# A two-layer graph network on Trainium2: the inputs laid out ahead of the kernel in place of transposes on the chip

## The chip, the cores and the metric

The kernel runs on one core of one Trainium2 chip. The time is the device time of one execution in microseconds. Engines are called PE (TensorE, the matrix engine), DVE (VectorE), ACT (ScalarE), POOL (GpSimd) and SP (SyncE, which issues most transfers). Arithmetic on the host before and after the launch is not part of the time.

## The reference

There are N = 12500 nodes with F = 96 features, and E = 400000 edges with D = 32 attributes, sorted by their target `dst`. Two layers are computed:

```python
msg  = relu(x[src] + edge_attr @ We + be)
aggr = segment_sum(msg, dst)                        # over the edges
h = relu((x + aggr) @ W1 + b1) @ W2 + b2
h = relu(batchnorm(h, over nodes) * gamma + beta)
x1 = layernorm(x + h)

norm = deg_inv_sqrt[src] * deg_inv_sqrt[dst]        # edges and self-loops
for _ in range(2): g = segment_sum(norm * g[src], dst)   # from g = x1
out = layernorm(x1 + g)
```

## The kernel before

**Tiles.** The nodes are cut into 98 windows of 128, and the edges into 625 "supers" of 640 edges (G = 5 chunks of 128). Five supers (RING) make a turn, and 125 turns (TURNS) are phase 1, a hardware loop on every engine. Each super has one of 5 slots s for its buffers.

**The prologue** loads `dst` and `src` as 125 rows of 3200 (`raw`), and DVE casts both to f32 (L936), reduces and checks them (L940 to L961) and casts constants (to L968). PE turns them into columns of one chunk each (transposes at L529, 50 of them); DVE takes these into `src_all` and `dst_all`, 50 copies at L975. PE transposes 50 more (L536), which ACT copies at L777. DVE adds the bias `be` to x (L981), SP stores the sum to DRAM as `xb_scratch` (L382), and DVE goes on with the flat order of the edges from L993 on (counting of pairs, tables of window numbers for each engine). SP stores counts of pairs and loads them back spread over all partitions.

**A super of phase 1.** POOL issues 5 indirect transfers (L513), each of which gathers 128 rows of `xb_scratch` by `idx` into `rows`; it waits until the buffer is free (`rows_free`, set by DVE's L1214). SP loads the edge attributes, 80 KB (`load_ea`, L394). PE transposes them (`turn_ea`, L588 and L589), ACT copies the result to `eaT` (`take`, L767 and L768), and PE multiplies by the weights (`embed`: L598 with `We4`, We four times as diagonal blocks, 384 columns, and L600, 96 columns). DVE adds rows and product (`combine`, L1214), ACT applies relu (L821). DVE makes one-hot rows of the targets (L1168), with which PE sums the messages by node (L561); DVE adds the sums to `agg` (L1185). Beside it run three "visits" a super, in which the dense counts of (target, source) pairs that the hops need are built: one-hots on DVE (L1155, L1157) and on ACT (`low_rows`, L797 to L801), products on PE (L626, L633), copies on ACT (L811), stores by SP (L404, L408). The work is written so that DVE starts super k + 1 (L1168, L1214, visits) before it adds super k (L1185), and PE and ACT run `turn_ea` and `take` two supers ahead, behind the visits of the current one.

**The turn's control.** At the start of a turn each engine reads its words of window numbers (L333, TENSOR_LOAD) and unpacks them into registers. The branches and the loop's jump (L1245 on DVE) are instructions too.

**Behind phase 1** come the two products with a batchnorm and the first layernorm (`add_h` and what follows), whose result is stored as `x1_scratch` and `g0_scratch`; then two hops, each of dense windows on PE (L725, from the stored counts) and of turns with gathers from `g_scratch`. Each hop has a DVE loop at L1374 that takes dense windows and a turn at a time; the loop's code is in the program once for each hop. The end loads x1 again (L465), adds, normalizes and stores `out`.

The order on each engine is that of the text of its block. Waits are on semaphores. The engines' queues that matter here are SP's, one in order for all its loads and stores, and POOL's.

Of the kernel before, what the change touches and what calls it, by code (L numbers as in the profile page):

```python
# [36 lines left out]
P = 128  # L37
# [3 lines left out]
def gnn_kernel(nc, x, src, dst, ea, We, be, W1, b1, W2, b2, gamma, beta, out):  # L41
    N, F = x.shape
    E, D = ea.shape
# [9 lines left out]
    assert E % (SUPER * RING) == 0 and ROWS <= P and 4 * D == P and F * G <= 512  # L53
# [32 lines left out]
    x1_dram = nc.dram_tensor("x1_scratch", (WINDOWS * P, F), F32, kind="Internal").ap()  # L86
    xb_dram = nc.dram_tensor("xb_scratch", (WINDOWS * P, F), F32, kind="Internal").ap()
# [5 lines left out]
    with ExitStack() as ctx:  # L93
# [9 lines left out]
        eaT_ps = bank[0]  # L103
# [43 lines left out]
        raw = {n: wide[0:ROWS, i * RING * SUPER:(i + 1) * RING * SUPER].bitcast(I32) for i, n in enumerate(("src", "dst"))}  # L147
        flt = {n: wide[0:ROWS, (2 + i) * RING * SUPER:(3 + i) * RING * SUPER] for i, n in enumerate(("src", "dst"))}
# [29 lines left out]
        be_all = sb("be_all", [P, F])  # L178
        We4 = sb("We4", [P, 4 * F])
# [5 lines left out]
        ea_sb = sb("ea_sb", [P, RING, G * D])  # L185
        eaT = sb("eaT", [P, 2 * P])
# [26 lines left out]
        before_sub = agg[:, 0:SUBS + 1]  # L213
# [13 lines left out]
        s_xb = sem("s_xb")  # L227
# [12 lines left out]
        flat_turned = sem("flat_turned")  # L240
        flat_taken = sem("flat_taken")
# [15 lines left out]
        idx_turned = sem("idx_turned")  # L257
# [5 lines left out]
        ea_turned = sem("ea_turned")  # L263
        eaT_taken = sem("eaT_taken")
# [90 lines left out]
        def _(sp):  # L355
            for n, t in (("src", src), ("dst", dst)):
                sp.dma_start(raw[n], t.rearrange("(r e) -> r e", r=ROWS)).then_inc(s_raw, 16)
            sp.dma_start(nxt_i[0:ROWS - 1, :], dst[RING * SUPER:].rearrange("(r e) -> r e", e=RING * SUPER)[:, 0:1],
                         allow_slow_non_contiguous=True).then_inc(s_nxt, 16)
            sp.dma_start(nxt_i[ROWS - 1:ROWS, :], dst[E - 1:E].rearrange("(a e) -> a e", a=1)).then_inc(s_nxt, 16)  # L360
            sp.wait_ge(s_xz, 1)
            sp.dma_start(xs3[:, 0:WINDOWS - 1, :], nodes(x[0:N - TAIL, :])).then_inc(s_x, 16)
            sp.dma_start(xs3[0:TAIL, WINDOWS - 1, :], x[N - TAIL:N, :]).then_inc(s_x, 16)
            sp.dma_start(be_all[:, :], be.rearrange("(a f) -> a f", a=1).to_broadcast([P, F])).then_inc(s_x, 16)
            sp.wait_ge(s_wz, 1)
            for j in range(4):
                sp.dma_start(We4[j * D:(j + 1) * D, j * F:(j + 1) * F], We).then_inc(s_w, 16)
# [13 lines left out]
            sp.wait_ge(s_xb, 1)  # L381
            sp.dma_start(nodes(xb_dram), agg3[:, :, 0:F]).then_inc(s_tab, 16)  # L382
# [5 lines left out]
            sp.wait_ge(s_tab, 16)  # L388
            sp.dma_start(before_sub, cnt_dram[0:SUBS + 1].rearrange("(a n) -> a n", a=1).to_broadcast([P, SUBS + 1])
                         ).then_inc(s_cntd, 16)  # L390
            ea_v = ea.rearrange("(k p g) d -> k p (g d)", p=P, g=G)
            sp_to = sp.alloc_register("sp_to")

            def load_ea(t, s):  # L394
                return sp.dma_start(ea_sb[:, s, :], ea_v[bass.ds(t * RING + s, 1), :, :].rearrange("k p e -> (k p) e")
                                    ).then_inc(ea_in[s], 16)
# [23 lines left out]
            for s in range(RING):  # L420
                load_ea(0, s)
            sp.wait_ge(s_vis, VIS)
            with sp.Fori(0, TURNS - 1) as t:
                turn(t, False)
            turn(TURNS - 1, True)

            def store_norm(i, nw):
# [3 lines left out]
                sp.dma_start(nodes(x1_dram)[:, bass.ds(i * NORM, nw), :], step_windows(xs, F, i, nw)).then_inc(s_x1, 16)  # L431
# [39 lines left out]
            sp.wait_ge(s_out, 16 * (NORMS + 2))  # L471

        @block.gpsimd
        def _(pool):
            nc.gpsimd.memset(xs3[:, WINDOWS - 1, :], 0.0).then_inc(s_xz, 1)
            nc.gpsimd.memset(We4[:, :], 0.0).then_inc(s_wz, 1)
# [19 lines left out]
            pool.wait_ge(s_vis, 1)  # L496
            nc.gpsimd.memset(agg[:, :], 0.0).then_inc(s_zero, 1)

            pool.wait_ge(idx_taken, 2 * RING * G + 1)
            for p in range(3):  # L500
# [3 lines left out]
                table = [xb_dram, *g_dram][p]  # L504

                pool.wait_ge(s_tab, 16 * (1 + p * (NORMS + 1)))
# [12 lines left out]
        def _(pe):  # L519
            pe.wait_ge(s_const, 12)  # L520
            pe.wait_ge(s_flt, 2)
            for b in range(RING):
                for g in range(G):

                    if b:
                        pe.wait_ge(idx_taken, 2 * ((b - 1) * G + g + 1))
                    for i, n in enumerate(("src", "dst")):
# [915 lines left out]
```

## Time and profile before

| | us |
|---|---|
| median of 3 runs | 8933.7 |
| fastest, slowest of them | 8908.7, 8937.17 |
| span of the profiled execution | 8938.0 |
| time of the profiled execution beside its span | not listed apart; at least the span |
| prologue, to the first L1168 | 0 to 147.25 |
| phase 1, to the last L1185 | 147.25 to 4513.99 |
| products, norms and first layernorm | to about 4680 |
| two hops | to about 8831 |
| second layernorm and output | to 8938 |

All times in rows are microseconds from the start of the span, unless marked ns. An engine's busy time leaves out its register, branch and semaphore instructions; "[7.50 <-issue]" behind an instruction means that the engine was idle for 7.50 us before it, and that no semaphore released it. [...] DVE and its sequencer DVEq (registers, branches, table loads) are listed apart.

### The profile page before, as it was taken

To read this page: it belongs to the slowest core of one execution; us is meant where nothing else is said; L and a number is where in the kernel's file an instruction comes from. 1 tells how busy PE (TensorE), PEld (TensorE's weight loads), DVE (VectorE), ACT (ScalarE), POOL (GpSimd) and SP (SyncE) were. 2 spreads that over 40 slices of the span, in tenths; PEclk is the share of its full clock that TensorE was granted. 3 is DMA by queue.
4 is the path that set the end of the run, shared out by engine and by line. 5 is a ranking of instruction groups with operands and counts; after the bars stand their busy time and mean duration, and the time that the engine had idled before them with its cause. 6 is when DMAs were issued, how large, how long until landed. Compare 5 with 4: busy or idle time off the path is not lost. (4 is left out here: it accounts for less than half of the span.)

```text
span 8938.0 us, 181807 instructions
## 1 busy us (share of the span) xinstructions
PE 7452.5 (83%) x36037; PEld 6160.8 (69%) x36038; DVE 3917.5 (44%) x11728; ACT 2265.8 (25%) x5781; POOL 5804.6 (65%) x5896
## 2 busy tenths in 40 slices
PE   4777777777777777777749999999998999999995
PEld 2444444444444445444529999999998999999995
DVE  6666666666666666666671122222221122222224
ACT  2555555455544544444430000000000000000000
POOL 3777777677777767776704477677774477666772
PEclk7888888788888878888875556566665575555665
DMA  3233333333333433444423334333434343343433
GB/s 85 63 74 80 87 89 91 91 97 99 100 99 100 104 102 103 104 105 104 106 75 139 139 122 136 121 130 129 134 124 137 129 144 129 122 136 123 138 123 86
DMA packets 649684, 982.65 MB, mean 110 GB/s; under 512 B 200713, under 2 KB 538652, under 8 KB 632781
## 3 DMA queue, kind: packets, MB, share of 16 engines
q1 hardware_dynamic: 448180, 682.09, 22.2%
q0 software_dynamic: 188000, 289.14, 15.1%
q14 instruction: 755, 6.18, 0.2%
q10 hardware_dynamic: 12722, 4.80, 0.2%
q8 instruction: 27, 0.44, 0.0%
HBM read 751.67 MB, written 223.87 MB: 109 GB/s over the span
## 5 line engine op out<-in xcount | busy, mean ns | idle before, releaser
L513 POOL DMA_INDIRECT rows<-xb_scratch,idx x3125 | 3095.8, 991 | 1264.2 <-issue 900.0
L513 POOL DMA_INDIRECT rows<-g_scratch,idx x2750 | 2697.0, 981 | 1621.8 <-issue 974.1
L725 PE MATMUL count_ps<-xs,wide 128*128 128x96 f32 x12152 | 2774.0, 414 | 138.9 <-DVE agg L1350 85.3
L725 PEld LDWEIGHTS count_ps<-xs,wide 128*128 128x128 f32 x12152 | 2718.3, 314 | 152.8 <-issue 98.6
L1168 DVE SCALAR_TENSOR_TENSOR hot<-dst_all,base,node 128x640 f32<-128x640 f32 x1405 | 1222.4, 883 | 1444.3 <-issue 1440.4
L1185 DVE TENSOR_TENSOR agg<-agg,bank 128x97 f32 (+3 forms) x1175 | 321.3, 273 | 3022.9 <-PE bank L561 2926.2
L633 PE MATMUL count_ps<-wide 128*128 128x392 bf16 x3750 | 1113.5, 385 | 399.7 <-DVE wide L1157 371.0
L561 PE MATMUL bank<-rows,hot 128*128 128x96 f32 x6820 | 1441.2, 395 | 0.4 <-DMA rows<-g_scratch,idx 0.4
L1157 DVE TENSOR_SCALAR wide<-wide,sub_base 128x392 bf16<-128x392 f16 x3750 | 1378.5, 389 | 22.1 <-PE count_ps L633 13.8
L561 PEld LDWEIGHTS bank<-rows,hot 128*128 128x128 f32 x6820 | 1380.7, 306 | 1.3 <-issue 0.8
L811 ACT COPY wide<-count_ps 128x392 f32 x1875 | 903.2, 482 | 1788.2 <-PE count_ps L633 1651.6
L561 PE MATMUL bank<-msg,hot 128*128 128x97 f32 x7220 | 1238.2, 315 | 0.0
L561 PEld LDWEIGHTS bank<-msg,hot 128*128 128x128 f32 x7220 | 1135.5, 226 | 131.7 <-issue 56.2
L889 ACT ACTIVATE lroot<-lmv,eps 128x8 f32<-128x8 f32 x26 | 7.8, 301 | 4320.5 <-DVE lmv L1309 4320.5
L626 PEld LDWEIGHTS count_ps<-zero_b 128*128 128x128 bf16 x1875 | 205.0, 109 | 1238.8 <-issue 1190.1
L626 PE MATMUL count_ps<-zero_b 128*128 128x1 bf16 x1875 | 341.4, 182 | 626.9 <-ACT wide L811 351.3
L1155 DVE TENSOR_SCALAR wide<-wide 128x128 bf16<-128x128 f16 x2500 | 697.0, 279 | 0.9 <-issue 0.4
L598 PE MATMUL bank<-We,eaT 128*128 128x384 f32 x1250 | 640.0, 600 | 13.6 <-ACT eaT L768 12.8
L633 PEld LDWEIGHTS count_ps<-wide 128*128 128x128 bf16 x3750 | 236.9, 103 | 502.6 <-issue 413.9
L1214 DVE TENSOR_TENSOR msg<-rows,bank 128x480 f32<-128x480 f32 x625 | 407.8, 652 | 380.9 <-PE bank L600 379.0
L797 ACT ACTIVATE wide<-node,wide 128x128 bf16<-128x128 f32 x1250 | 433.5, 394 | 36.2 <-issue 17.4
L600 PEld LDWEIGHTS bank<-We,eaT 32*128 32x128 f32 x1250 | 219.8, 219 | 263.6 <-issue 263.6
(174 smaller groups left out, 3047.8 us busy)
## 6 DMA issues: line engine op xcount, KB each, us to landing
wide<-counts_scratch SPq DMA_DIRECT2D x124, 3136.0 KB
counts_scratch<-wide SPq DMA_DIRECT2D x992, 196.0 KB
ea_sb<-in_edge_attr_dram SPq DMA_DIRECT2D x625, 80.0 KB
rows<-xb_scratch,idx POOLq DMA_INDIRECT x3125
rows<-g_scratch,idx POOLq DMA_INDIRECT x2750
counts_scratch<-wide SPq DMA_DIRECT2D x883, 0.8 KB
g_scratch<-agg SPq DMA_DIRECT2D x24, 384.0 KB, 3.0
xb_scratch<-agg SPq DMA_DIRECT2D x1, 4704.0 KB, 19.8
```

What stands on the lines that cost most here:

```text
L513: pool.indirect_dma_start(rows[:, s, g * F:(g + 1) * F], None, table, bass.IndirectOffsetOnAxis(ap=idx[:, s * G + g:s * G + g + 1], axis=0 ...
L561: mm = nc.tensor.matmul(seg_ps[s % 2][:, at:at + width], rows_of[s][:, g, :], rhs(g), start=(g == 0), stop=(g == G - 1))
L598: nc.tensor.matmul(emb_ps[s % 2][:, 0:4 * F], eaT[:, 0:P], We4[:, :], start=True, stop=True)
L626: nc.tensor.matmul(count_ps[:, bass.ds(opened, 1)], zero_b[:, :], zero_b[:, 0:1], start=True, stop=False, skip_group_check=True)
L633: mm = nc.tensor.matmul(count_ps[:, bass.ds(to, SUBW)], low_hot[:, at * P:(at + 1) * P], key_hot[:, at * SUBW:(at + 1) * SUBW], start=Fals ...
L725: mm = nc.tensor.matmul(bank[5][:, 0:F], blocks[half][:, :, i], xs3[:, v, :], start=(v == 0), stop=(v == WINDOWS - 1))
L797: sq = nc.scalar.activation(low_hot[:, at * P:(at + 1) * P], node[:, :], ACT.Square, bias=src_c[:, bass.ds(chunk + c, 1)])
L811: nc.scalar.copy(stage_a[:, slot, :, :].rearrange("p h (d v) -> p h d v", d=SUBN), count_ps[:, bass.ds(at, SUBW)].rearrange("p (d h v) -> ...
L1155: nc.vector.tensor_scalar(low_hot[:, at * P:(at + 1) * P], key_no[:, 0:P], src_c[:, bass.ds(chunk + c, 1)], 0.0, ALU.add, ALU.is_equal)
L1157: th = nc.vector.tensor_scalar(key_hot[:, at * SUBW:(at + 1) * SUBW], key_no, sub_base[:, bass.ds(wb, 1)], dst_c[:, bass.ds(chunk + c, 1)] ...
L1168: return nc.vector.scalar_tensor_tensor(out=rows_of[s], in0=d, scalar=base[:, bass.ds(w, 1)], in1=node[:, :].unsqueeze(1).to_broadcast([P, ...
L1214: nc.vector.tensor_tensor(msg3[s][:, :, 0:F], rows[:, s, :].rearrange("p (g f) -> p g f", f=F), emb_ps[s % 2][:, 0:G * F].rearrange("p (g ...
```

## The change

The host now passes `x_tiles` (x as 128 partitions of 98 windows), `dst_rows` and `dst_next` (the 125 rows, and the element behind each), `src_tiles` and `dst_tiles` (a column a chunk) and `ea_tiles` (the attributes of each super, transposed, 160 rows of 128). The output is written as tiles and put in order on the host.

- All transposes of inputs on the chip go: 100 in the prologue with the 50 DVE and 50 ACT copies behind them, and per super the 2 of `turn_ea` with the 2 copies of `take`. `src` is no longer loaded and cast as rows.
- `be` goes into the product. `ea_sb` gets a row of ones (set once), `We3` and `We2` have 3 and 2 diagonal blocks of We and a last row of `be`. The product's columns are 288 and 192 where they were 384 and 96. L981, `be_all` and `xb_scratch` with its store and its wait go, and POOL gathers in phase 1 from `x` itself.
- `load_ea` is two transfers (96 and 64 rows of 512 bytes) in place of one (128 rows of 640 bytes). The first five supers are loaded ahead of the counts of pairs.
- x is loaded into `xs` at the start of phase 1, on SP's queue, ahead of the stores of counts of the first turn. DVE waits for it ahead of the first product behind phase 1.
- The checks' scratch and the counts' spread copy lie in `xs` in place of `agg`, and POOL clears `agg` earlier. x1 is stored and loaded, and out stored, as contiguous pieces per partition.

```diff
-            for n, t in (("src", src), ("dst", dst)):
-                sp.dma_start(raw[n], t.rearrange("(r e) -> r e", r=ROWS)).then_inc(s_raw, 16)
...
+            sp.dma_start(dst_raw[0:SPREAD, :], dst_rows[0:SPREAD, :]).then_inc(s_raw, 16)
+            sp.dma_start(dst_raw[SPREAD:ROWS, :], dst_rows[SPREAD:ROWS, :]).then_inc(s_raw, 16)
+            sp.dma_start(src_all[:, :].bitcast(I32), src_tiles).then_inc(s_tiles, 16)
+            sp.dma_start(dst_ci[:, 0:CHUNKS], dst_tiles).then_inc(s_tiles, 16)
...
+                sp.dma_start(ea_sb[0:3 * D, s, 0:P], ea_tiles[bass.ds(t * RING + s, 1), 0:3 * D, :].rearrange("k r p -> (k r) p")
+                             ).then_inc(ea_in[s], 16)
+                sp.dma_start(ea_sb[0:2 * D, s, P:2 * P], ea_tiles[bass.ds(t * RING + s, 1), 3 * D:5 * D, :].rearrange("k r p -> (k r) p")
+                             ).then_inc(ea_in[s], 16)
...
-                        sp.wait_ge(ea_turned, t * RING + (RING + s + 1))
+                        sp.wait_ge(embedded, t * RING + (s + 2))
                         load_ea(t + 1, s)
...
             sp.wait_ge(s_vis, VIS)
+            sp.dma_start(xs[:, :], x_tiles).then_inc(s_x, 16)
             with sp.Fori(0, TURNS - 1) as t:
...
-                table = [xb_dram, *g_dram][p]
+                table = [x, *g_dram][p]
...
-            def turn_ea(t, s):
-
-                k = t * RING + s
-                pe.wait_ge(ea_in[s], t * 16 + 16)
-
-                pe.wait_ge(eaT_taken, k + 1)
-                nc.tensor.transpose(eaT_ps[:, 0:P], ea_sb[:, s, 0:P], ident[:, :])
-                nc.tensor.transpose(eaT_ps[0:D, P:2 * P], ea_sb[:, s, P:P + D], ident[:, :]).then_inc(ea_turned, 1)
...
-                    pe.wait_ge(eaT_taken, k + 2)
+                    pe.wait_ge(ea_in[s], t * 32 + 32)
...
-                    nc.tensor.matmul(emb_ps[s % 2][:, 0:4 * F], eaT[:, 0:P], We4[:, :], start=True, stop=True)
+                    nc.tensor.matmul(emb_ps[s % 2][:, 0:3 * F], ea_sb[0:3 * D + 1, s, 0:P], We3[0:3 * D + 1, :], start=True, stop=True)
                 else:
-                    nc.tensor.matmul(emb_ps[s % 2][:, 4 * F:5 * F], eaT[0:D, P:2 * P], We4[0:D, 0:F],
+                    nc.tensor.matmul(emb_ps[s % 2][:, 3 * F:5 * F], ea_sb[0:2 * D + 1, s, P:2 * P], We2[0:2 * D + 1, :],
                                      start=True, stop=True).then_inc(embedded, 1)
...
-            def take(t, s):
-                k = t * RING + s
-
-                act.wait_ge(embedded, k + 1)
-                act.wait_ge(ea_turned, k + RING + 1)
-                nc.scalar.copy(eaT[:, 0:P], eaT_ps[:, 0:P])
-                nc.scalar.copy(eaT[0:D, P:2 * P], eaT_ps[0:D, P:2 * P]).then_inc(eaT_taken, 1)
...
-            for n in ("dst", "src"):
-                nc.vector.tensor_copy(flt[n], raw[n]).then_inc(s_flt, 1)
+            nc.vector.tensor_copy(dst_flt, dst_raw).then_inc(s_flt, 1)
...
-            nc.vector.tensor_tensor(agg3[:, :, 0:F], xs3, be_all[:, :].unsqueeze(1).to_broadcast([P, WINDOWS, F]),
-                                    ALU.add).then_inc(s_xb, 1)
```

On DVE, between the last cast of constants and the check's sum (`okay`), the program before has, with 50 rows of L975 of which the first two stand here:

```order
L968 CAST spare<-spare_i 125x15
L975 CAST src_all<-bank 128x125
L975 COPY dst_all<-bank 128x125
...
L978 COPY idx<-src_all 128x25
L981 TENSOR_TENSOR agg<-xs,be_all 128x98x96
L984 TENSOR_SCALAR okay<-bank 128x1
L993 CAST hot<-wide 128x3125
L994 TENSOR_SCALAR wide<-wide 128x3125
```

and the changed program, in the same place:

```order
L906 CAST spare<-spare_i 125x15
L907 CAST dst_all<-wide 128x3125
L909 TENSOR_SCALAR okay<-bank 128x1
L916 TENSOR_SCALAR wide<-src_all 128x3125
```

The 50 copies and L981 are gone, the copy to `idx` has moved ahead of the casts, and one cast makes `dst_all`. In all, 52 fewer DVE instructions stand ahead of the loop of phase 1; the loop itself (from L1245 before, L1166 now, with L333, now L328, as its first load) has the same instructions as before.

On ACT, between the last visit of a super and the rows of the next, the program before has:

```order
L351 ISA
L811 COPY wide<-count_ps 128x392
L765 REGISTER_ALU
L766 REGISTER_ALU
L767 COPY eaT<-bank 128x128
L768 COPY eaT<-bank 32x128
L351 REGISTER_ALU x2
L351 ISA
L797 ISA
L797 ACTIVATE wide<-node,wide 128x128
```

and now:

```order
L346 ISA
L755 COPY wide<-count_ps 128x392
L346 REGISTER_ALU x2
L346 ISA
L741 ISA
L741 ACTIVATE wide<-node,wide 128x128
```

The two copies and the waits for PE's transposes in front of them are gone; L741 follows the visit's copy at once. On PE the pair L588 and L589 is gone from the same place behind the segment products.

## Rows read from the trace of the kernel before

**Rows 1.** The page, costliest groups: the two kinds of gathers on POOL.
```profile
L513 POOL DMA_INDIRECT rows<-xb_scratch,idx x3125 | 3095.8, 991 | 1264.2 <-issue 900.0
L513 POOL DMA_INDIRECT rows<-g_scratch,idx x2750 | 2697.0, 981 | 1621.8 <-issue 974.1
```

**Rows 2.** Tile xb_scratch: POOL's gathers of phase 1, POOL's wait, the store's landing.
```profile
L513 POOL DMA_INDIRECT rows<-xb_scratch,idx x3125: 938/944/1595, 124.8 to 4483.7; - x196
...
  DVE msg L1214: 364.2, 178
...
DMA to landing us min/median/max: 19.8/19.8/19.8
```

**Rows 3.** Windows of phase 1 and of the second hop: busy us (instructions), clock, DMA share, GB/s.
```profile
400.00:4400.00 4000.00, 3049.66 (x15190) 1928.38 (x15190) 2550.77 (x8086) 2001.07 (x5137) 2827.28 (x2857) 0.83 0.38 96
...
7260.00:8825.00 1565.00, 1533.13 (x7325) 1528.20 (x7325) 334.03 (x762) 0.00 (x0) 1100.13 (x1124) 0.61 0.38 126
```

**Rows 4.** Waits of DVE in 0 to 4500: total us, times, longest us.
```profile
DVE hot L1168 <- issue: 1063.5, 250, 8.4
DVE msg L1214 <- PE bank L600: 377.1, 413, 2.2
```

**Rows 5.** Timeline of DVE in one turn: its one-hots of the 1st, 2nd and 4th super.
```profile
2405.71 0.88 DVE L1168 SCALAR_TENSOR_TENSOR hot<-dst_all,base,node 128x640 f32<-128x640 f32 x1 [7.50 <-issue]
...
2410.24 0.88 DVE L1168 SCALAR_TENSOR_TENSOR hot<-dst_all,base,node 128x640 f32<-128x640 f32 x1
...
2420.55 0.88 DVE L1168 SCALAR_TENSOR_TENSOR hot<-dst_all,base,node 128x640 f32<-128x640 f32 x1
```

**Rows 6.** Lines L1245 and L333 at that turn's jump.
```profile
L1245 DVEq COMPARE_BRANCH  x1: 56/56/56, 2398.1 to 2398.1; - x1
L1245 DVEq FUSED_REGOPS  x1: 63/63/63, 2401.9 to 2401.9; - x1
...
L333 DVEq TENSOR_LOAD <-tab_dve x1: 2100/2100/2100, 2402.0 to 2402.0; - x1
```

**Rows 7.** Queue of instruction fetches: packets, MB; 400:4400, then 4463:4466 behind the loop.
```profile
q14 instruction: 570, 4.67, 0.4%
...
q14 instruction: 1, 0.01, 0.8%
```

**Rows 8.** Timeline of DVE at the first L1168 behind the jump, L1374, each hop.
```profile
5231.83 0.89 DVE L1168 SCALAR_TENSOR_TENSOR hot<-dst_all,base,node 128x640 f32<-128x640 f32 x1 [2.44 <-issue]
...
7254.82 0.88 DVE L1168 SCALAR_TENSOR_TENSOR hot<-dst_all,base,node 128x640 f32<-128x640 f32 x1 [8.32 <-issue]
```

**Rows 9.** Timeline of all engines: ACT and PE between two supers of phase 1.
```profile
2520.64 0.48 ACT L811 COPY wide<-count_ps 128x392 f32 x1 [1.14 <-PE count_ps L633]
...
2521.26 0.27 ACT L767 COPY eaT<-bank 128x128 f32<-128x128 f32 x1
...
2521.70 0.69 ACT L797 ACTIVATE wide<-node,wide 128x128 bf16<-128x128 f32 x2
```

**Rows 10.** Timeline of DVE ahead of the first turn.
```profile
37.85 3.56 DVE L936 CAST wide<-wide 125x3200 f32<-125x3200 int32 x2 [34.25 <-DMA wide<-in_dst_dram]
...
57.11 0.37 DVE L975 CAST src_all<-bank 128x125 uint32<-128x125 f32 x1
...
69.58 9.95 DVE L981 TENSOR_TENSOR agg<-xs,be_all 128x9408 f32<-128x9408 f32 x1
...
80.06 1.79 DVE L993 CAST hot<-wide 128x3125 f32<-128x3125 int32 x1 [0.46 <-ACT wide L777]
...
147.25 0.89 DVE L1168 SCALAR_TENSOR_TENSOR hot<-dst_all,base,node 128x640 f32<-128x640 f32 x1 [4.72 <-issue]
```

**Rows 11.** Timeline of DVE: the last add of phase 1.
```profile
4513.99 0.26 DVE L1185 TENSOR_TENSOR agg<-agg,bank 128x97 f32 x1 [4.58 <-PE bank L561]
```

**Rows 12.** Waits of SP's queue in 100 to 4500.
```profile
SPq L305 <- ACT wide L811: 1842.6, 1806, 9.1
```

**Rows 13.** Timeline of SP at the start of the output stage.
```profile
8831.74 8.51 SPq L465 DMA_DIRECT2D xs<-x_scratch  x5
```

More of the change, by code:

```diff
@@ L38, with gnn_kernel @@
 EPS = 1e-5
-def gnn_kernel(nc, x, src, dst, ea, We, be, W1, b1, W2, b2, gamma, beta, out):
+def gnn_kernel(nc, x, x_tiles, dst_rows, dst_next, src_tiles, dst_tiles, ea_tiles, We, be, W1, b1, W2, b2, gamma, beta, out):
     N, F = x.shape
-    E, D = ea.shape
+    E, D = dst_rows.shape[0] * dst_rows.shape[1], We.shape[0]
     WINDOWS = -(-N // P)
@@ L52, in gnn_kernel @@
     ROWS = SUPERS // RING
-    assert E % (SUPER * RING) == 0 and ROWS <= P and 4 * D == P and F * G <= 512
+    assert E % (SUPER * RING) == 0 and ROWS <= P and 4 * D == P and F * G <= 512 and G == 5
+    SPREAD = ROWS // 16 * 16
+    WEIGHTS = 16 * (5 * 2 + 2 + 4)
     FD = F + 1
@@ L146, in gnn_kernel @@
         wide = sb("wide", [P, 4 * RING * SUPER])
-        raw = {n: wide[0:ROWS, i * RING * SUPER:(i + 1) * RING * SUPER].bitcast(I32) for i, n in enumerate(("src", "dst"))}
-        flt = {n: wide[0:ROWS, (2 + i) * RING * SUPER:(3 + i) * RING * SUPER] for i, n in enumerate(("src", "dst"))}
+        dst_raw = wide[0:ROWS, 2 * RING * SUPER:3 * RING * SUPER].bitcast(I32)
+        dst_flt = wide[0:ROWS, 3 * RING * SUPER:4 * RING * SUPER]
         h2T = wide[0:F, 0:WINDOWS * P]
@@ L520, in _ @@
             pe.wait_ge(s_const, 12)
[L521 to L527, printed above, removed]
-                        v = flt[n][:, b * SUPER:(b + 1) * SUPER].rearrange("r (q g) -> r g q", g=G)[:, g, :]
-                        nc.tensor.transpose(bank[g][:, i * P:i * P + ROWS], v, ident[0:ROWS, 0:ROWS]).then_inc(idx_turned, 1)
-            for c in range(RING * G):
-                if c >= 3:
-                    pe.wait_ge(flat_taken, 2 * (c - 2))
-                for i, n in enumerate(("src", "dst")):
-                    nc.tensor.transpose(bank[5 + c % 3][:, i * P:i * P + ROWS], flt[n][:, c * P:(c + 1) * P],
-                                        ident[0:ROWS, 0:ROWS]).then_inc(flat_turned, 1)
             pe.wait_ge(s_chk, 6)
-            pe.wait_ge(idx_taken, 2 * RING * G)
             nc.tensor.matmul(bank[0][:, 0:1], ones[0:ROWS, :], check2[:, 0:1], start=True, stop=True).then_inc(s_tot, 1)
@@ L654, in turn @@
                             between=lambda: visit(t, s, 2, (codes >> 6) & 7))
-                    if s < RING - 2 or not last:
-                        turn_ea(*following[2])
             with pe.Fori(0, TURNS - 1) as t:
@@ L828, in turn @@
                         take_counts(t, s, i, (row[s] >> (10 * i)) & 1)
-                    if s < RING - 2 or not last:
-                        take(t + (s + 2) // RING, (s + 2) % RING)
                     if s < RING - 1 or not last:
@@ L839, in _ @@
                 low_rows(0, 0, i, word)
-            take(0, 1)
             with act.Fori(0, TURNS - 1) as t:
@@ L1432 @@
     arrays, args = {}, []
+    laid_out = _laid_out(_np, **{name: _np.asarray(a) for name, a in inputs.items()})
     for name in _INS:
-        a = _np.ascontiguousarray(inputs[name])
+        a = _np.ascontiguousarray(laid_out[name])
         arrays[f"in_{name}_dram"] = a
@@ L1441 @@
     r = _run(nc, [arrays], core_ids=[0])
-    return r.results[0]["out_0_dram"]
+    tiles = _np.asarray(r.results[0]["out_0_dram"]).reshape(_P, _WINDOWS, _FEATURES)
+    return tiles.transpose(1, 0, 2).reshape(_WINDOWS * _P, _FEATURES)[0:_NODES]
```

152 lines of the change are left out of this document (62 added, 90 removed).

## The prediction

> **What bounds the kernel now.** I read the page first, and in it the costliest groups: POOL's 3125 gathers of phase 1 cost 3095.8 us, and 900.0 us more pass between them as issue [rows 1]. That is (3095.8 + 900.0) / 3125 = 1.279 us a gather and, with 25 in a turn, 31.97 us: what POOL needs for a turn if nothing holds it up. Phase 1 lasts from DVE's first one-hot at 147.25 to its last add at 4513.99 [rows 10, 11], which is 34.93 us for each of 125 turns. So POOL waits some 3 us a turn, and the tile view says for whom: 364.2 us in all for DVE's L1214, which frees the rows' buffers [rows 2]. The windows show nothing full in phase 1: in 4000 us PE is busy 3050, DVE 2551, ACT 2001, POOL 2827; in the second hop PE is busy 1533 of 1565 [rows 3]. The hops are bound by PE's dense windows, which the change doesn't touch. The question is thus what holds DVE back, and how far POOL's 31.97 lies below it.
>
> The waits of DVE have one large row: L1168 behind "issue", 1063.5 us, 8.5 a turn [rows 4]. The timeline puts nearly all of it at one place in a turn: the first one-hot comes after 7.50 us of idleness, while the super behind it then takes only 4.53 (2405.71 to 2410.24) and the two behind that 10.31, or 5.2 each [rows 5]. Inside those 7.50 us the loop's jump is issued at 2398.1 and the loop's first instruction runs at 2401.9: 3.8 us in which DVE waits for no semaphore. Then comes the load of the table, 2.1 us, and some 1.7 us of registers [rows 6]. The instruction queue tells what the 3.8 us are: 570 packets of 8192 bytes in 4000 us, or 114.5 turns, so 5 a turn [rows 7]. The code of the loop is fetched anew every turn.
>
> **Whether it is still fetched after the change.** A piece of 8192 bytes would be 128 instructions, and the straight code behind the loop bears this out: single packets [rows 7] come where DVE has reached its instructions 710, 837, 972 and 1094 (counted in the built program, in which a row of the listing may be several), so the borders lie near 62 + 128j. The loop L1245 is the instructions 269 to 591, across the borders 318, 446 and 574: four pieces. The hops' loop L1374 is a second witness: it is in the program twice. At 1519 to 1851 it touches three pieces, and L1168 behind the jump waits 2.44 us; at 2217 to 2549 it touches four, and the wait is 8.32 [rows 8]. The change takes 52 DVE instructions from ahead of the loop, which shifts it to 217 to 539: borders 318 and 446, three pieces. So I expect the fetch at the jump to end, for a reason that the change doesn't name. The table's load and the registers stay. In the hops the first copy moves to 1468 to 1800, four pieces, and would stall; PE's 98% share hides it as it hides the second copy's now.
>
> [...]
>
> **The start.** DVE now waits until 37.85 for `dst` and `src` [rows 10]. The new loads are 4.7 MB in tiles; as a store of the same size landed in 19.8 us [rows 2], I take 23 (bounds 20 and 33: the old one came at 37.85 with 3.1 MB and x in flight beside it). From there: one cast in place of two, 1.8 (half of 3.56); from the end of the casts at 41.4 to 57.11 the same 15.7; then one cast as L993, 1.8, in place of 50 copies, L981 (9.95) and their waits, which last to 81.85; and from there to the first one-hot the same 65.4 [rows 10]. With 0.2 for the copy to `idx` that is 23 + 0.2 + 1.8 + 15.7 + 1.8 + 65.4 = 107.9 in place of 147.25: **−39**, between −29 and −42. PE's and ACT's 100 transposes and 50 copies lie beside DVE's and go with them. POOL's first 25 gathers need only `idx` and are done long before. The counts' loads and stores in the 65.4 stay.
>
> **A turn.** On ACT the visit's copy ends at 2521.12, `take` runs from 2521.26, and L797 begins at 2521.70 [rows 9]. Without the two copies L797 starts 0.58 earlier, less some 0.1 because a product of 97 rows and 288 columns now stands where 384 stood and 192 where 96 stood; the total of columns is 480 before and after. PE's next visit needs ACT's copies, so about 0.5 us comes off in the supers in which this chain leads, three of five as I read the turn [rows 5]: 1.7 a turn (bounds 0 and 2.5). DVE's wait for L600, 377.1 us [rows 4], is part of this chain and the larger part of what goes. DVE's side of a turn becomes 34.93 − 3.8 − 1.7 = 29.4. That is below POOL's 31.97, so **POOL becomes the bound**, and what DVE saves beyond 3 us is lost. I take 32.2 for a turn: POOL's own pitch and a little for the late turns, in which more supers have two windows.
>
> Then the end of phase 1 follows from POOL. Its 26th gather can go when the first L1214 is done, near 109; the other 124 turns take 124 x 32.2 = 3993; the last add follows the last gather by about 10 (landing, L1214, relu, sums; now 30, since POOL is ahead of DVE by up to a ring). 109 + 3993 + 10 = 4112 where 4514 stands [rows 11]: **−402**. Of this 39 are the start, some 340 the turns and 20 the lag.
>
> **Small terms.** SP has one more transfer a super; it waits 1842.6 us in phase 1 [rows 12], and 625 issues of some 0.4 us hide in that. If that cover were gone, it would cost 2 us a turn. x's load of 4.7 MB now stands on SP's queue ahead of the first turn's stores of counts and attributes: by the store's 19.8 us [rows 2], between 0 and 8 after what the visits' buffers absorb, I take **+5**. At the end SP's 5 first issues of x1 take 8.51 us [rows 13]; contiguous pieces should take **−3** (bounds 0 and −6). The wait for x ahead of the products is long past.
>
> **Sum.** −402 + 5 − 3 = −400 against the profiled execution's span of 8938.0, that is 8538. The median of the runs is 8933.7, 4 below the span, within their spread of 28. I say **8540**.
>
> **Rivals.**
> A, as above. With no wait of POOL at all (31.97) and the start at its best it is 8500; with DVE's late turns at 32.6 and a slow start, 8605.
> B, the fetch stays, because what decides it is not three pieces against four, or the borders lie otherwise than I reckon. For it: two loops are few witnesses, and a loop of 322 instructions stays one of 322. Against it: the same code with and without a stall [rows 8]. DVE bounds, with 34.93 − 1.7 = 33.2: 108 + 125 x 33.2 = 4258, −256, and with the small terms 8684.
> C, the fetch goes but PE and ACT, which have caught up under it so far, take its place as the wait, and `take` was hidden: for it speaks the short super behind the jump, 4.53 against 5.2 [rows 5]. A turn of 34.6 gives 108 + 4325 = 4433, −81, 8859.
> D, slower: POOL is the bound, and gathers from `x` itself are dearer than those from a scratch tensor. No row shows a gather from an input. The point from which it decides is where 109 + 3100p + 10 = 4514, p = 1.418 us a gather against 1.279. At 0.16 more a gather, p = 1.44, the end is at 4583 and the time 9009. Against it: gathers from `g_scratch` and from `xb_scratch` cost 981 and 991 ns [rows 1], though their contents and places differ. The longest single gather is 1595 ns [rows 2].
> E, the first loads come no earlier and the turns don't move: within 27 us of 8934.
>
> **Chances.** A 0.72, B 0.18, C 0.05, D 0.03, E 0.02. About 0.3% (27 us) is what a measurement of this kernel tells from no change. A, B and C lie beyond it: faster 0.95, same 0.02, slower 0.03. The range reaches from A's best, with a few us for a pitch below 1.279, to the middle of B: 8490 to 8690. It leaves out half of B, C, D and E.
>
> **What would show it.** Step by step in the new profile: no gap of 3.8 us at the jump of L1166, and its L1076 to one-hot idleness near 3.7 instead of 7.5; instruction packets in phase 1 near none; POOL's waits for DVE small, and now DVE waiting for the gathers' landing; POOL busy and issue together 32 us a turn; the first one-hot near 108, the last add near 4112; hops as long as before. Wrong would be: a first one-hot after 118 (the loads), packets still at 5 a turn (B), DVE waiting for PE's embed as before (C), or gathers above 1.0 us (D).

## The result and the profile after

The changed kernel takes 8603.1 us (median of 4 runs, 8574.3 to 8624.4), the kernel before 8921.2 (4 runs, 8901.4 to 8937.2). The ratio is 0.9643, 95% interval 0.9599 to 0.9687. The profiled execution has a span of 8608.0. The forecast was 8540 with a range of 8490 to 8690: the time lies inside, 63 us above the number.

From the page of the changed kernel, the span, the queue of instruction fetches (packets, MB, share) and the two groups of gathers, which answer to [rows 1]:

```profile
span 8608.0 us, 178485 instructions
...
q14 instruction: 259, 2.12, 0.1%
...
L507 POOL DMA_INDIRECT rows<-in_x_dram,idx x3125 | 3135.6, 1003 | 1005.9 <-issue 958.3
L507 POOL DMA_INDIRECT rows<-g_scratch,idx x2750 | 2698.1, 981 | 1622.6 <-issue 785.3
```

From the tile view of `rows` in 0 to 4300: the gathers of phase 1 with minimum, median and longest time and first and last start; POOL's wait for DVE, which answers to [rows 2]; and, new, DVE's wait for the gathers:

```profile
L507 POOL DMA_INDIRECT rows<-in_x_dram,idx x3125: 939/944/5004, 19.5 to 4152.9; - x196
...
  DVE msg L1135: 47.6, 3
...
  DVE idx L1058: 592.3, 392
```

The windows of phase 1 and of the two hops (busy us and instructions of PE, weight loads, DVE, ACT, POOL; clock as a share of full speed, DMA share, GB/s), beside [rows 3]:

```profile
400.00:4100.00 3700.00, 2860.21 (x13981) 2139.93 (x13980) 2537.04 (x8031) 1767.15 (x3969) 2835.97 (x2836) 0.75 0.40 102
4332.90:6426.00 2093.10, 2013.31 (x9517) 2003.19 (x9517) 406.76 (x922) 0.00 (x0) 1357.46 (x1375) 0.59 0.38 128
6452.00:8501.30 2049.30, 1988.75 (x9517) 1981.51 (x9517) 404.60 (x921) 0.00 (x0) 1340.62 (x1375) 0.62 0.39 131
```

Waits of DVE, 0 to 4500 (total us, times, longest), beside [rows 4]:

```profile
DVE hot L1089 <- issue: 596.0, 252, 4.7
DVE idx L1058 <- DMA rows<-in_x_dram,idx: 592.3, 392, 3.0
...
DVE msg L1135 <- PE bank L566: 55.3, 79, 1.0
```

The jump of the phase 1 loop in one turn, and the first one-hot behind it, beside [rows 5, 6]:

```profile
L1166 DVEq COMPARE_BRANCH  x1: 66/66/66, 2405.4 to 2405.4; - x1
L1166 DVEq FUSED_REGOPS  x1: 63/63/63, 2405.7 to 2405.7; - x1
...
2409.61 0.88 DVE L1089 SCALAR_TENSOR_TENSOR hot<-dst_all,base,node 128x640 f32<-128x640 f32 x1 [3.87 <-issue]
```

The start, the end of phase 1, POOL's 26th gather and the loads of x1, beside [rows 10, 11, 13]:

```profile
18.27 1.82 DVE L875 CAST wide<-wide 125x3200 f32<-125x3200 int32 x1
...
102.46 0.88 DVE L1089 SCALAR_TENSOR_TENSOR hot<-dst_all,base,node 128x640 f32<-128x640 f32 x1 [4.75 <-issue]
...
4163.99 0.26 DVE L1106 TENSOR_TENSOR agg<-agg,bank 128x97 f32 x1 [4.51 <-PE bank L536]
...
104.79 0.94 POOL L507 DMA_INDIRECT rows<-in_x_dram,idx  x1 [45.94 <-DVE msg L1135]
...
L460 SPq DMA_DIRECT2D xs<-x_scratch x13: 342/342/357, 8502.8 to 8526.9; - x13
```

The reading: the roles in phase 1 have changed. POOL waited 364 us for DVE's L1214; it now waits 48, of which 45.9 are the one wait at the start. DVE waits 592 us for gathers. The jump is issued at 2405.4 and the loop begins at 2405.7, where 3.8 us lay between; the one-hot behind it waits 3.87 instead of 7.50, which is the load of the table (L328, 2.15 us at 2405.8) and the registers. In 400:4100 the queue of instruction fetches has no packet at all. A gather's pitch is (4152.9 − 104.79) / 3099 = 1.306 us, or 32.66 us for 25. Phase 1 is (4163.99 − 102.46) / 125 = 32.49 a turn, POOL's.

By stretch, against the span before of 8938.0:

| | before | after | forecast of the difference | measured |
|---|---|---|---|---|
| first one-hot | 147.25 | 102.46 | −39 | −45 |
| last add of phase 1 | 4513.99 | 4163.99 | −402, the start among it | −350, the start among it |
| first load of x1 behind the hops | 8831.74 | 8502.8 | −397, x's load (+5) among it | −329 |
| end | 8938.0 | 8608.0 | −400 | −330 |

So phase 1 gave 52 us less than forecast, and the hops, forecast as unchanged, took 21 back: hop 1 grew by 28.6 us (2064.5 to 2093.1), and hop 2 shrank by 7.3 (2056.6 to 2049.3).

### The profile page after: what moved, and what is told of

Same layout as the page of the kernel before. It is cut to its first block and busy times, and to the rows that moved or that the text cites. A ratio compares the mean times of both kernels' runs of the same rounds, so it can differ in the third digit from the quotient of the medians.

```text
span 8608.0 us, 178485 instructions
## 1 busy us (share of the span) xinstructions
PE 7227.8 (84%) x34687; PEld 6377.8 (74%) x34688; DVE 3893.9 (45%) x11678; ACT 2010.6 (23%) x4481; POOL 5845.5 (68%) x5896
## 5 line engine op out<-in xcount | busy, mean ns | idle before, releaser
L507 POOL DMA_INDIRECT rows<-in_x_dram,idx x3125 | 3135.6, 1003 | 1005.9 <-issue 958.3
L598 PE MATMUL count_ps<-wide 128*128 128x392 bf16 x3750 | 1220.5, 417 | 466.2 <-DVE wide L1078 442.3
L536 PE MATMUL bank<-rows,hot 128*128 128x96 f32 x6820 | 1423.8, 391 | 26.9 <-issue 26.0
L536 PEld LDWEIGHTS bank<-msg,hot 128*128 128x128 f32 x7220 | 1362.4, 256 | 77.1 <-issue 55.5
L536 PEld LDWEIGHTS bank<-rows,hot 128*128 128x128 f32 x6820 | 1362.7, 303 | 31.3 <-issue 30.6
L536 PE MATMUL bank<-msg,hot 128*128 128x97 f32 x7220 | 1307.8, 331 | 0.1
L1076 DVE TENSOR_SCALAR wide<-wide 128x128 bf16<-128x128 f16 x2500 | 676.0, 270 | 1.3 <-issue 1.1
L564 PE MATMUL bank<-We,ea_sb 97*128 97x288 f32 x1250 | 534.7, 517 | 22.9 <-DVE tab_pe L1027 22.9
L1058 DVE COPY idx<-src_all 128x5 uint32 (+1 forms) x1175 | 218.3, 186 | 610.2 <-DMA rows<-in_x_dram,idx 592.3
L741 ACT ACTIVATE wide<-node,wide 128x128 bf16<-128x128 f32 x1250 | 433.4, 393 | 9.8 <-issue 0.4
```

The costliest lines, as they stand in the source:

```text
L507: pool.indirect_dma_start(rows[:, s, g * F:(g + 1) * F], None, table, bass.IndirectOffsetOnAxis(ap=idx[:, s * G + g:s * G + g + 1], axis=0 ...
L536: mm = nc.tensor.matmul(seg_ps[s % 2][:, at:at + width], rows_of[s][:, g, :], rhs(g), start=(g == 0), stop=(g == G - 1))
L564: nc.tensor.matmul(emb_ps[s % 2][:, 0:3 * F], ea_sb[0:3 * D + 1, s, 0:P], We3[0:3 * D + 1, :], start=True, stop=True)
L598: mm = nc.tensor.matmul(count_ps[:, bass.ds(to, SUBW)], low_hot[:, at * P:(at + 1) * P], key_hot[:, at * SUBW:(at + 1) * SUBW], start=Fals ...
L741: sq = nc.scalar.activation(low_hot[:, at * P:(at + 1) * P], node[:, :], ACT.Square, bias=src_c[:, bass.ds(chunk + c, 1)])
L1076: nc.vector.tensor_scalar(low_hot[:, at * P:(at + 1) * P], key_no[:, 0:P], src_c[:, bass.ds(chunk + c, 1)], 0.0, ALU.add, ALU.is_equal)
```

## The experiments

Each ratio is against the kernel before on the same chip; the experiments ran on several chips, and where two of them are compared with each other, the text says whether they share one. A turn is read from DVE's jumps: the source view of the loop's line gives 123 jumps in all, and (last − first) / 122 is the turn. For the kernels before and after:

```profile
L1245 DVEq COMPARE_BRANCH  x123: 50/56/56, 180.8 to 4450.1; - x123
```

```profile
L1166 DVEq COMPARE_BRANCH  x123: 59/66/66, 134.2 to 4099.0; - x123
```

That is (4450.1 − 180.8) / 122 = 34.99 and (4099.0 − 134.2) / 122 = 32.50.

### The code moved, and nothing else (e1)

On the kernel before, ahead of `dve.wait_ge(s_raw, 32)`, where DVE waits for the first loads anyway:

```diff
+            for i in range(60):
+                nc.vector.memset(pad[:, i:i + 1], 0.0)
             dve.wait_ge(s_raw, 32)
```

> The kernel before with 60 small memsets of an unused tile on DVE, issued while DVE waits for the first loads, so they cost nothing themselves; they move the loop of phase 1 from DVE instructions 269-591 (four pieces of 128) to 329-651 (three). Theory S (the refetched code at the jump holds DVE back): instruction packets in phase 1 fall from 5 a turn to none, the gap of 3.8 us at the jump goes, a turn falls from 34.9 to POOL's own 32.4 (1.296 us a gather), and the time falls by 250 to 315 us, to 8610-8680. Rival C (PE and ACT had caught up under the gap and take its place): packets and gap go too, but the turn stays within 34.0-34.9, the time at 8810-8920. Rival P (pieces have nothing to do with it): packets stay at 5 a turn and the time at 8920.

Measured: 8601.8 us (4 runs, 8580.5 to 8617.0), ratio 0.9652 (0.9625 to 0.9679). Sixty memsets of an unused tile, 314 us less (8915.8 for the kernel before on this chip), 8 us below the range that was expected. The jumps of the loop and DVE's waits:

```profile
L1248 DVEq COMPARE_BRANCH  x123: 59/66/66, 182.4 to 4135.5; - x123
...
DVE hot L1171 <- issue: 593.9, 250, 4.7
DVE idx L1140 <- DMA rows<-xb_scratch,idx: 389.9, 297, 2.8
DVE msg L1217 <- PE bank L601: 216.6, 211, 2.2
```

The turn is (4135.5 − 182.4) / 122 = 32.40. The idleness of 1063.5 us ahead of L1168 [rows 4] has become 594, and DVE waits 390 us for gathers. This is theory S, and rivals C and P fall: the packets of the instruction queue are 13 between the first one-hot and the last add, 622 before, and the turn is not 34.0 to 34.9.

### The change without the shift (e2)

```diff
+            for i in range(52):
+                nc.vector.memset(pad[:, i:i + 1], 0.0)
             dve.wait_ge(s_tiles, 32)
```

> The changed kernel with 52 small memsets on DVE in the same idle place, which put the loop back to DVE instructions 269-591. Theory S in the prediction's size (DVE's side of a turn without the fetch 29.4): packets at 5 a turn, turns of 33.2, time 8680-8700. With what the first turns of the changed kernel show (26.8 to 28.1 us while POOL is still ahead): DVE's side with the fetch is 30.6-32, still below POOL's 32.4, so packets come back and the time hardly moves, +0 to +40 us. Rival P: no packets, no difference.

Measured: 8559.7 us (4 runs, 8543.6 to 8574.9), ratio 0.9596 (0.9576 to 0.9615): not slower than the changed kernel, but lower, by 52 us than e3 (below), which ran on the same chip and takes as long as the changed kernel. Both sizes that were expected, 8680 to 8700 and +0 to +40 us, were missed. Jumps, fetch packets in 400:4100, and waits:

```profile
L1169 DVEq COMPARE_BRANCH  x123: 50/56/56, 133.9 to 4135.5; - x123
...
q14 instruction: 561, 4.60, 0.5%
...
DVE hot L1092 <- issue: 1035.2, 250, 9.0
DVE msg L1138 <- PE bank L567: 145.7, 283, 1.1
```

The refetch is back, 561 packets, and so is the idleness ahead of the one-hot. Yet the turn is (4135.5 − 133.9) / 122 = 32.80, only 0.30 above the changed kernel's, 37 us in all. POOL waits for DVE 72.5 us in all, 46.4 of them once at the start, so it is still close to being the bound. The price that the prediction gave rival B, 33.2 a turn and 8684, was wrong. That the time went down instead of up lies in hop 1, which takes 2026.2 us here, 2093.1 in the changed kernel and 2094.3 in e3; why is told below. Either part of the change alone, the shorter chain or the shifted code, brings DVE's side to POOL's pitch or near it; both together bring no more.

### The source of the gathers (e3)

```diff
+            sp.dma_start(xc_dram[:, :], x).then_inc(s_xc, 16)
...
-                table = [x, *g_dram][p]
+                table = [xc_dram, *g_dram][p]
```

> The changed kernel with x copied DRAM to DRAM into a scratch tensor at the start, and the gathers of phase 1 from that copy. If the source has no price: time within 15 us of the changed kernel's, mean gather 1003 ns as there. If gathers from the input tensor are dearer (rival D in small): mean gather back at 991 ns and below, and 3125 x 12 ns = 38 us or more less.

Measured: 8611.9 us (4 runs, 8574.0 to 8626.4), ratio 0.9646 (0.9618 to 0.9674), mean gather 1001 ns against 1003. Gathers from the input tensor cost no more than those from the copy, and rival D's mechanism has no place here. The gathers of e1, from `xb_scratch` at nearly the same turn, take 995 ns; what makes the rest of the 12 ns over [rows 1] stays open.

### What lies under POOL: four gathers of five (e4, e7, e8, e9)

To see DVE, PE and ACT without POOL, the fifth gather of each super in phase 1 is left out:

```diff
-                        for g in range(G):
+                        for g in range(G - 1 if p == 0 else G):
```

with the waits on `gathered` in step and the missing rows set to zero once. On the changed kernel:

> The changed kernel with four of the five gathers of each super of phase 1; the fifth chunk's rows are left at zero, so a fifth of the gathered rows is missing from the messages. If POOL is the bound of a turn: POOL needs 20 x 1.31 = 26.2 us, and the turn falls to DVE's, PE's and ACT's own side, 27 to 30 us, the time by 330 to 680 us, to 7920-8270. If something else bounds a turn now, the turn stays at 32.4 and the time at 8600.

Measured: 8041.4 us (2 runs, ratio 0.9020), within the 7920 to 8270 that were expected. POOL is the bound of the changed kernel. The other three are the kernel before, the kernel before with e1's memsets, and the changed kernel with e2's:

> The kernel before with four of five gathers in phase 1 (the fifth chunk's rows left at zero), so that POOL needs some 26 us a turn and what is left is the other engines' own side, with the refetch and with transposes. If DVE with the refetch was the bound, as the prediction has it: 34.0-34.9 us a turn, hardly less than with all gathers. If POOL shared in it: 33 or less.

> The same without the refetch (60 memsets ahead, loop in three pieces; the fifth chunk's rows left at zero). If the refetch is a plain sum: 3.8 less than the run beside it, about 30.8-31.1 a turn. If PE and ACT catch up under the gap and take part of it back: 31.5-33.

> The changed kernel with the refetch put back (52 memsets ahead) and four of five gathers in phase 1 (the fifth chunk's rows left at zero). The changed kernel with four gathers and no refetch took 28.25 us a turn. If the refetch is a plain sum: 32.0. If there is slack under it: 29-31. With e7 and e8 this gives the price of the refetch and of the transposes with their copies one by one and together.

Each of these three ran once: e7 took 8936.3 us and e8 8400.2 on one chip, e9 8530.5 on another, and e4 ran on a third. The turns below are thus each from one profile. The jumps, the same view for e4, e7, e8 and e9 in this order:

```profile
L1167 DVEq COMPARE_BRANCH  x123: 59/66/66, 133.8 to 3577.3; - x123
```

```profile
L1246 DVEq COMPARE_BRANCH  x123: 50/56/56, 180.7 to 4477.4; - x123
```

```profile
L1249 DVEq COMPARE_BRANCH  x123: 59/66/66, 180.0 to 3977.3; - x123
```

```profile
L1170 DVEq COMPARE_BRANCH  x123: 50/56/56, 134.3 to 4111.1; - x123
```

| turn, us | refetch at the jump | without it | the refetch costs |
|---|---|---|---|
| with transposes and their copies (e7, e8) | 35.22 | 31.12 | 4.10 |
| without them (e9, e4) | 32.60 | 28.23 | 4.37 |
| the transposes cost | 2.62 | 2.89 | |
| all five gathers: before, e1 | 34.99 | 32.40 | 2.59 |
| all five gathers: e2, after | 32.80 | 32.50 | 0.30 |

The rows "with transposes" and "without" are the kernel before and the changed kernel, so the price of the transposes holds all that the change does within a turn, the bias in the product and the two loads of attributes too; these were not set apart.

With four gathers, DVE's side is no longer held by POOL, and the two prices are nearly a plain sum: 4.1 or 4.4 for the refetch, 2.6 or 2.9 for the transposes, 6.99 for both. Nothing catches up under the gap. The refetch costs a little more than the gap of 3.8 that was read; the clock granted in phase 1 goes along with it (0.82 in e7 and 0.91 in e8, 0.80 in e9 and 0.87 in e4), and what of the rest is the clock's isn't told apart. With all five gathers, where POOL needs some 32.5 a turn, each alone gives 2.2 to 2.6, and both give 2.5. Of the 6.99 us a turn by which the change shortened DVE's side, 2.5 were to be had. e7's turn is a little above that of the kernel before with five gathers (35.22 against 34.99), and above the 34.0 to 34.9 that were expected, so POOL had no share in that bound. e8's 31.1 is what a plain sum was expected to give; e9's 32.6 is 0.6 above it.

### The loops of the hops (e5, e6, e10, e11, e12)

The change moved hop 1's loop from three pieces to four (DVE instructions 1468 to 1800), and hop 2's stayed in four. Memsets ahead of the first loads and between the hops set each loop by itself:

```diff
+            for i in range(10):
+                nc.vector.memset(pad[:, i:i + 1], 0.0)
             dve.wait_ge(s_tiles, 32)
...
             for h in range(2):
+                for i in range(70 if h else 0):
+                    nc.vector.memset(pad2[:, i:i + 1], 0.0)
```

That is e6, with 10 memsets ahead of the loops and 70 between the hops. e11 has 10 and none, e12 has 1 and 80. e5 and e10 are one kernel, the control, with 1 and none, on two chips.

> Control: the changed kernel with one more memset on DVE ahead of the loops, which changes no loop's count of pieces (3, 4, 4). Both theories: as the changed kernel, 8575-8625, packets about 0, 119 and 118 in phase 1 and the two hops.

> The changed kernel with 10 memsets ahead of the loops and 70 between the hops, which put all three loops into three pieces of 128 instructions. Packets near none in phase 1 and in both hops. Theory H (the refetch in the hops is not hidden by PE): hop 1 falls from 2093 to 2026-2065 us and hop 2 from 2049 to about 2030, the time by 40-80 us against the control of the same chip, to 8520-8560. Rival K (the hops only follow the clock that PE is granted, and the refetch is hidden): at the same clock the same hop times, the medians within 15 us.

> Control: the changed kernel with one memset more, pieces of the three DVE loops (phase 1, hop 1, hop 2) 3, 4, 4. Both theories: 8570-8625.

> Ten memsets ahead: pieces 3, 3, 4. Theory H (the refetch in the hops costs what PE does not hide): 15-45 us less than the control of the same chip, hop 1 at 2045 or less with a clock of 0.62 or more. Rival K (it is hidden, and the hops follow a clock that differs by itself): within 12 us of the control.

> One memset ahead and 80 between the hops: pieces 3, 4, 3. Theory H: 10-40 us less than the control, by hop 2 alone. Rival K: within 12 us of it.

| kernel | pieces: phase 1, hop 1, hop 2 | median us (runs) | ratio, interval |
|---|---|---|---|
| e5 | 3, 4, 4 | 8610.1 (5) | 0.9672 (0.9643 to 0.9700) |
| e6 | 3, 3, 3 | 8575.7 (5) | 0.9634 (0.9609 to 0.9660) |
| e10 | 3, 4, 4 | 8590.0 (6) | 0.9649 (0.9616 to 0.9683) |
| e11 | 3, 3, 4 | 8546.1 (5) | 0.9596 (0.9567 to 0.9624) |
| e12 | 3, 4, 3 | 8584.9 (6) | 0.9635 (0.9604 to 0.9666) |

e5 and e6 share a chip, as do e10, e11 and e12. Moving hop 1's loop into three pieces gives 44 us (e10 to e11), and moving both hops' loops gives 34 (e5 to e6). Moving hop 2's loop alone gives 5 (e10 to e12), which the runs don't tell from nothing. e2 has hop 1 in three too, and 8559.7. The intervals of the ratios overlap, by 0.0008 for e10 and e11 and by 0.0017 for e5 and e6, so neither size is sure; but the direction is the same in both pairs, and every run of e11 but one lies below every run of e10. Of what theory H forecast, e11's 15 to 45 us came, e6's 40 to 80 did not (34; hop 2 took 2072.5 us and not 2030), and e12's 10 to 40 did not.

What hop 1 pays, from the changed kernel: waits of PE in the hop; the jump at 5086.5 and what follows it:

```profile
PE count_ps L687 <- DVE agg L1272: 40.7, 29, 1.4
PE bank L536 <- issue: 23.0, 14, 2.7
...
L1296 DVEq COMPARE_BRANCH  x1: 56/56/56, 5086.5 to 5086.5; - x1
L1296 DVEq FUSED_REGOPS  x1: 207/207/207, 5092.6 to 5092.6; - x1
...
5099.40 0.89 DVE L1089 SCALAR_TENSOR_TENSOR hot<-dst_all,base,node 128x640 f32<-128x640 f32 x1 [12.79 <-issue]
5100.39 2.42 PE L536 MATMUL bank<-rows,hot 128*128 128x96 f32 x10 [2.45 <-issue]
```

and the same waits of PE in e11, with the packets of the instruction queue in the same stretch, 4345:6345:

```profile
PE count_ps L688 <- DVE agg L1275: 43.2, 30, 1.7
PE bank L537 <- DMA rows<-g_scratch,idx: 1.0, 1, 1.0
...
q14 instruction: 4, 0.03, 0.0%
```

In the changed kernel the jump alone takes 6.1 us (5086.5 to 5092.6), DVE's one-hot comes after 12.79 us without work, and PE, the engine that bounds the hop, starts its products 0.1 us after the one-hot that they need, with 2.45 us of idleness ahead: 14 times, 23 us. That the engine waits there for the one-hot is read from the order in time, since the view names no releaser. In e11 that wait is gone. The 8.3 us in the second copy [rows 8] stay hidden.

But four pieces alone don't make PE wait. In e1 hop 1's loop lies in four pieces too, at 1579 to 1911 (60 behind 1519 to 1851), and 119 packets are fetched in the hop. Its window, PE's only wait in 4700:6380 (for DVE's adds of dense windows, much as in the kernel before), and a one-hot behind the jump:

```profile
4373.40:6413.00 2039.60, 1985.88 (x9517) 1978.90 (x9517) 405.28 (x922) 0.00 (x0) 1352.35 (x1375) 0.63 0.40 131
...
PE count_ps L726 <- DVE agg L1353: 35.4, 25, 1.4
...
5131.71 0.88 DVE L1171 SCALAR_TENSOR_TENSOR hot<-dst_all,base,node 128x640 f32<-128x640 f32 x1 [8.40 <-issue]
```

Over the 14 profiles hop 1 takes 2079 to 2112 us in the six kernels whose loop begins at 1468 or 1469, just ahead of the border 1470 (the changed kernel, e3, e4, e5, e10, e12), with 23 to 29 us of these waits in each; and 1995 to 2065 in the other eight, without such waits, e1 and e8 with their four pieces among them. So what hop 1 pays goes with where the loop begins, not with the count of pieces as such. Hop 2 of the changed kernel, at 2166, lies between: DVE's one-hots come after up to 10.6 us, PE's products never wait for them, and only its waits for DVE's adds of dense windows are longer: 51.9 us in e10, against 44.3 in e12.

The waits are only part of what hop 1 pays. The windows of hop 1 and hop 2, of e10 and then of e11:

```profile
4338.30:6430.20 2091.90, 2009.43 (x9517) 1999.31 (x9517) 405.05 (x922) 0.00 (x0) 1362.14 (x1375) 0.60 0.39 128
6456.20:8483.90 2027.70, 1966.79 (x9517) 1959.77 (x9517) 405.87 (x921) 0.00 (x0) 1341.13 (x1375) 0.66 0.40 132
```

```profile
4328.20:6350.00 2021.80, 1966.63 (x9517) 1959.81 (x9517) 405.05 (x922) 0.00 (x0) 1364.00 (x1375) 0.66 0.40 132
6376.40:8432.60 2056.20, 1996.68 (x9517) 1989.79 (x9517) 403.53 (x921) 0.00 (x0) 1336.68 (x1375) 0.61 0.40 130
```

Hop 1 is 70 us shorter in e11, at a granted clock of 0.66 against 0.60, and hop 2 is 29 longer, at 0.61 against 0.66. By and large the hop's time goes with its clock: 2093 at 0.59 and 2049 at 0.62 in the changed kernel. The waits come on top: e12's hop 1, with them, takes 2079 at 0.63, and e1's and e6's, without, 2040 and 2045 at the same 0.63. The net, 41 us between e10 and e11, is about that of the medians. Why the clock differs between the hops, and whether the waits are its cause, no run here tells. So theory H holds for hop 1 and rival K for hop 2.

## Why the prediction came out as it did

- **The refetch at the jump goes: right.** It was the one step that the change's own words don't have, and e1 shows that it alone makes a turn as short as the whole change does. It costs 4.1 to 4.4 us a turn, where the gap of 3.8 was read. That a packet holds 128 instructions is the prediction's reading of four packets in the straight code behind the loop, of which [rows 7] shows the first. The other three, in 4475.5:4477.4, 4487.5:4489.5 and 4499:4502 of the kernel before:

```profile
q14 instruction: 1, 0.01, 1.7%
...
q14 instruction: 1, 0.01, 1.0%
...
q14 instruction: 1, 0.01, 1.0%
```

At the four, DVE has reached its instructions 710, 837, 972 and 1094 (counted as in the prediction): 128 a packet on average. In the changed kernel, packets start where it has reached 589, 713, 838, 957 and 1101 (4105.6, 4118.3, 4131.9, 4143.4 and 4157.2 us), again 128 apart on average. In e1, whose code is shifted by 60, they start at 710, 857, 966, 1098 and 1225 (4143.6, 4157.4, 4168.0, 4181.6 and 4196.1 us), 129 apart and at nearly the same numbers as before the shift. Two or three more packets of each kernel in the same stretch are outside this row (before, at 4477.8 and 4503.3, instructions 861 and 1135); no view says which engine a packet is for. In the five placements of the loop in phase 1 and the fourteen in the hops, the count of pieces from 62 + 128j told whether packets come: 5 a turn with four pieces, none with three (the table in the last section). Over whole stages that is 622 packets in phase 1 of the kernel before against 13 in e1 and 14 in the changed kernel, and 119 and 118 in the two hops of the changed kernel against 4 in hop 1 of e11 and in hop 2 of e1.

- **POOL becomes the bound: right** (e4). **Its pitch was mis-sized**, and this is most of the error: the prediction spread POOL's 900.0 us of issue over 3125 gathers, but the tile view counts them for 2947, and each of the others had its own 0.3 hidden under a wait for DVE. That is 0.305 a gather, with 0.991 a pitch of 1.296. The mean gather grew by another 0.012 to 1.003 (0.010 from the 26th gather on, 3103.53 us for 3100, which gives the 1.306 that was measured). The pitch taken (32.2 / 25 = 1.288) against 1.306 makes 3099 x 0.018 = 56 us.
- **The transposes' chain: the size off.** 1.7 a turn was forecast, 2.6 to 2.9 measured for all that the change does in a turn beside the refetch; that it is the chain of ACT and PE is argued from the rows, and no run takes the copies alone. The forecast 29.4 for DVE's side was 28.2. Neither shows in the time, since POOL covers it, but rival B's price hung on it.
- **Rival B's price: wrong.** With the refetch back, the turn is 32.80 and not 33.2, and the time 8560, not 8684. Some 67 us of this lie in hop 1, whose loop e2's memsets moved as well; with hop 1 as in the changed kernel, an estimate from these two figures is 8627.
- **The start: right within 6 us.** The loads were there at 18.2 instead of 23; from the cast to the first one-hot it is 84.2 us, 84.7 forecast.
- **Each term's share of the gain: the prediction's sum can't be told apart into stall and chain.** It counted what each takes from DVE's side; with POOL beneath, either alone gives nearly all.
- **x's load on SP's queue: no cost seen, +5 forecast.** The first turns, in which POOL is still ahead by its ring and x's load is on the queue, are shorter than the mean. Four jumps from 134.2 to 216.0 make 27.3 us each:

```profile
L1166 DVEq COMPARE_BRANCH  x4: 66/66/66, 134.2 to 216.0; - x4
```

- **"PE's 98% share hides it" in hop 1: wrong.** The prediction saw that hop 1's loop would come to lie in four pieces, and costed it at nothing, by hop 2's example. Moving the loop away gives 44 us, and 34 together with hop 2's. The example held for four pieces elsewhere (e1, e8: no wait of PE), and failed for the loop that begins at 1468 or 1469, just ahead of the border 1470 (23 to 29 us of waits). A share of busy time over the hop isn't cover at the place: PE needs DVE's one-hot at one point a turn, and there 12.8 us of delay reached it where 8.3 did not.
- **The end: −1, not −3.** From the first load of x1 to the end it is 105.2 us, 106.3 before.

The two errors that count are +56 for the pitch and +21 for the hops. With −4 for the start (POOL's 26th gather went at 104.79 and not at 109), +1 for the lag of the last add, −5 for x's load and +2 for the end they make up, within 1 us, the 70 between the forecast end of 8538 and the span of 8608.0. The forecast of 8540 thus came near by its mechanism in phase 1, and in part because hop 2 took back some of what hop 1 lost.

The best version of those run is e11, the change with ten memsets ahead: 8546 us, 0.9596 of the kernel before and about 0.5% below its control e10, the changed kernel with one memset more, on the same chip.

## What to carry to other kernels

When a loop's first instruction comes microseconds after its jump and no semaphore explains it, look at the instruction queue's packets per turn, and count where the loop's code lies; a few instructions more or less in the prologue can be worth as much as the work that an edit removes: here 60 memsets gave 314 us (e1), and the change as a whole 318. Before summing what an edit takes off an engine, work out the next bound beneath it from that engine's own pitch (busy and issue over the count of those that did not wait): the gain ends there, and two edits that each reach it are worth one. And take a shadow for cover only at the place where the covering engine next needs the result: here 12.8 us without work on DVE reached PE, and 8.3 did not.

## What the runs showed of the hardware beyond what was expected

- The packets of q14 between the first and the last jump of a loop (122 turns in phase 1, 23 in a hop), by where the loop begins among DVE's instructions and how many pieces of 128, with borders near 62 + 128j, it touches. The loop of phase 1 is 322 instructions long and those of the hops 332; no other length was tried.

| loop, begins at | pieces | kernels | packets in each |
|---|---|---|---|
| phase 1: 269 | four | before, e2, e7, e9 | 610 or 611 |
| phase 1: 217, 218, 227, 329 | three | changed, e1, e3, e4, e5, e6, e8, e10, e11, e12 | 0 or 1 |
| hop 1: 1468, 1469, 1579 | four | changed, e1, e3, e4, e5, e8, e10, e12 | 115 |
| hop 1: 1478, 1519, 1520 | three | before, e2, e6, e7, e9, e11 | 0 |
| hop 2: 2166, 2167, 2176, 2217, 2218 | four | before, changed, e2, e3, e4, e5, e7, e9, e10, e11 | 115 or 116 |
| hop 2: 2246, 2247, 2277 | three | e1, e6, e8, e12 | 0 |

- These packets are of 8192 bytes each (4.67 MB for 570 in [rows 7]). A second queue of instruction fetches, q8, moved 27 packets and 0.44 MB, some 16 KB each, in the whole kernel before.
- The loop of hop 1 that begins at 1468 pauses twice at its jump. In the changed kernel it is 6.1 us to the first instruction, as in e1 (5123.2 to 5129.4), and then 4.7 us between L1279 and L1280, with one packet in 5094:5097:

```profile
L1279 DVEq FUSED_REGOPS  x1: 98/98/98, 5092.9 to 5092.9; - x1
...
L1280 DVEq FUSED_REGOPS  x1: 74/74/74, 5097.6 to 5097.6; - x1
...
q14 instruction: 1, 0.01, 0.8%
```

In e1, where hop 1's loop begins at 1579, the same two lines (L1360 and L1361) lie 0.2 us apart. Over the 23 jumps the second pause is 3.7 to 3.9 us on average in the changed kernel, e3 and e4, between 1470 and 1471. In e5, e10 and e12, whose loop begins at 1469, it is 3.8 to 3.9 us and comes one instruction earlier in the loop, and so at the same border. DVE's one-hot behind the jump comes after up to 13.4 us without work (1468) and 13.3 (1469). The loops in four pieces that begin at 1579, 2217 and 2218 have the first pause alone, 5.9 to 6.2 us on average, and the one-hot after up to 8.8; those at 2166, 2167 and 2176 have 7.1 to 7.7 and up to 10.0 to 10.6, and what makes them longer is not shown.

- Work that DVE did here while it waited for the first loads cost next to nothing: e1's 60 memsets moved the first one-hot of the kernel before from 147.25 to 147.97.
